# Normalised rows for a 3x3 convolution on ScalarE in two operations a row group instead of three, with the third tap row loaded column-shifted

## What was changed

The third tap row gets a tile of its own, `xlast`, one column wider than the image. The lower half of the partitions is loaded one column to the right, the upper half at column 0; the column that is left over on each side is filled once an image with the mean, which the normalisation turns into zero. One operation of 128 partitions by 257 columns then takes the place of the two operations of 64 partitions by 256 columns. Steps 1 and 2 of each four have one operation each, step 3 has none. The tile is followed in memory by the same tiles as before, 8 elements further on. The matmuls and what they read are the same.

```diff
-        xraw = carve(128, 2 * P * W).rearrange("p (a r w) -> p a r w", a=2, w=W)
+        xraw = carve(128, P * W).rearrange("p (r w) -> p r w", w=W)
+        xlast = carve(128, P * (W + 1)).rearrange("p (r w) -> p r w", w=W + 1)
...
                         top = 1 if isinstance(j, int) and j == 0 and dy == 0 else 0
-                        sp.dma_start(xraw[64 * half:64 * half + 64, a, top:P],
+                        rows = slice(64 * half, 64 * half + 64)
+                        to = xlast[rows, :, 1 - half:1 - half + W] if a else xraw[rows, top:P, :]
+                        sp.dma_start(to,
                                      sv[:, bass.ds(j * 8 + (dy + top), P - top), :]).then_inc(xp_done, 16)
...
-                    p0, p1, a, w0 = ((0, 128, 0, 1), (0, 64, 1, 1), (64, 128, 1, 0))[part]
-                    i = fn(ynorm[p0:p1, k, a, w0:w0 + W, :], xraw[p0:p1, a].rearrange("p r w -> p w r"),
-                           ACT.Identity, bias=shift[p0:p1], scale=cols[p0:p1, 23:24])
-                    if part == 2:
-                        i.then_inc(yp_done, 1)
+                    if part == 0:
+                        fn(ynorm[:, k, 0, 1:1 + W, :], xraw.rearrange("p r w -> p w r"), ACT.Identity, bias=shift,
+                           scale=cols[:, 23:24])
+                    else:
+                        fn(ynorm[:, k, 1, 0:1 + W, :], xlast.rearrange("p r w -> p w r"), ACT.Identity, bias=shift,
+                           scale=cols[:, 23:24]).then_inc(yp_done, 1)
...
-                        for part in range(3):
+                        for part in range(2):
                             normalise_rows(0, 0, part)
-                    if s % SBROW >= 1 and s < NSB - SBROW:
+                    if s % SBROW in (1, 2) and s < NSB - SBROW:
...
-                v.tensor_copy(xraw[0:64, 0, 0, :], mean[0:64].to_broadcast([64, W]))
+                v.tensor_copy(xraw[0:64, 0, :], mean[0:64].to_broadcast([64, W]))
+                v.tensor_copy(xlast[0:64, :, 0], mean[0:64].to_broadcast([64, P]))
+                v.tensor_copy(xlast[64:128, :, W], mean[64:128].to_broadcast([64, P]))
 
                 for k in range(2):
                     v.memset(ynorm[:, k, 0, 0:1, :], 0.0)
-                    v.memset(ynorm[:, k, 0, W + 1:W + 2, :], 0.0)
-                    v.memset(ynorm[0:64, k, 1, 0:1, :], 0.0)
-                    v.memset(ynorm[0:64, k, 1, W + 1:W + 2, :], 0.0)
-                    v.memset(ynorm[64:128, k, 1, W:W + 2, :], 0.0)
+                    v.memset(ynorm[:, k, :, W + 1:W + 2, :], 0.0)
```

More of the change, by code:

```diff
@@ L80, in build @@
         WORK = 12612
-        AREA = 45400
+        AREA = 45408
         arena = sb("arena", [128, AREA])
```

## What the kernel has to compute

```python
def _L1_conv_ref(x, w_hidden, w_dw, w_proj, fft_param, ...):
    hidden = jnp.einsum('bchw,oc->bohw', x, w_hidden)              # 64 -> 304 channels
    hdw = lax.conv_general_dilated(hidden, w_dw, window_strides=(1, 1), padding='SAME',
                                   dimension_numbers=('NCHW', 'OIHW', 'NCHW'), feature_group_count=E4)
    q, k, v, v_value = jnp.split(hdw, 4, axis=1)
    qf = jnp.fft.rfft2(_patch(q))
    ...
    return jnp.einsum('bchw,oc->bohw', cat, w_proj)

x = x + _L1_conv_ref(_gn(x), ...)      # x: (8, 64, 256, 256) float32
```

## Baseline

| | before |
|---|---|
| time, median of 3 | 26920.37 us (26919.9 to 26933.68) |
| profiled execution, its own time | 26918.7 us |
| span of its profile | 26916.9 us |
| mean granted TensorE clock | 0.966 |
| TensorE (PE) matmul busy | 24291.5 us (90%) |
| VectorE (DVE) busy | 22746.5 us (85%) |
| ScalarE (ACT) busy | 20295.8 us (75%) |
| GpSimd (POOL) busy | 5503.8 us (20%) |
| L880, the normalising operation | 768 times, 3094.7 us, 4031 ns each |
| ScalarE's idle time before L880 | 168.7 us |
| matmul L702, idle before it | 262.8 us, of which 250.3 us ended by L880 |
| share of L880 in the chain that ended last | 11% |

### Profiler output for the unedited kernel

The page is one execution under the profiler, slowest core; times in us unless marked ns, Lnnn a source line. Parts: engine busy times, 40 slices in busy tenths (PEclk is TensorE's granted clock), DMA queues, the critical chain, the costliest instruction groups (busy, mean ns, idle before and its releaser), DMA issues.

```text
span 26916.9 us, 372091 instructions
## 1 busy us (share of the span) xinstructions
PE 24291.5 (90%) x104762; PEld 15660.7 (58%) x104762; DVE 22746.5 (85%) x30521; ACT 20295.8 (75%) x32088; POOL 5503.8 (20%) x5124
## 2 busy tenths in 40 slices
PE   5799997999979999799997999979999799997999
PEld 2466654666446664466644666456664566645666
DVE  6788887888878888788887888878888788887888
ACT  3688866888668886688866888668886688866887
POOL 0222212222122221222212222122221222212222
PEclk9899998999989999899998999989999899998999
DMA  2222212222122221222213222132221322113221
GB/s 49 75 49 51 48 32 74 48 50 48 33 75 51 49 50 28 76 50 48 50 28 80 50 51 48 24 82 48 50 48 25 83 52 49 45 25 85 50 48 45
DMA packets 1187769, 1379.34 MB, mean 51 GB/s; under 512 B 52390, under 2 KB 1120530, under 8 KB 1121170
## 3 DMA queue, kind: packets, MB, share of 16 engines
q1 hardware_dynamic: 1187347, 1374.72, 21.7%
HBM read 1104.11 MB, written 270.34 MB: 51 GB/s over the span
## 4 chain that ended last, share of the span: by engine, by line
issue 33%; PE 29%; ACT 29%; POOL 2%; SPq 2%; DVE 2%; ACTq 1%; DMA 1%; POOLq 0%; DVEq 0%
ACT arena L880 11%; PE psum L681 6%; PE psum L682 6%; PE psum L702 6%; PE psum L739 4%; PE psum L719 3%; ACT arena L950 3%; ACT arena L898 3%; ACT arena L953 2%; ACT arena L952 2%; POOL arena L999 2%; PE psum L703 2%; ACT arena L890 2%; PE psum L748 1%; ACT arena L913 1%
## 5 line engine op out<-in xcount | busy, mean ns | idle before, releaser
L702 PE MATMUL psum<-WA,arena 128*128 128x304 f32 x24576 | 7078.8, 424 | 262.8 <-ACT arena L880 250.3
L702 PEld LDWEIGHTS psum<-WA,arena 128*128 128x128 f32 x24576 | 4593.4, 190 | 2148.5 <-issue 641.4
L1030 POOL TENSOR_SCALAR arena<-arena 128x12 f32<-128x12 f32 x1024 | 844.8, 825 | 13374.7 <-DVE arena L1422 13374.7
L880 ACT ACTIVATE arena<-arena,cols 64x2048 f32<-64x2048 f32 (+1 forms) x768 | 3094.7, 4031 | 168.7 <-DVE arena L1326 144.2
L1237 DVE SCALAR_TENSOR_TENSOR arena<-arena,tap_w 128x512 f32<-128x512 f32 x4096 | 3094.5, 756 | 145.4
L703 PE MATMUL psum<-WB,arena 128*128 128x304 f32 x8192 | 2767.2, 419 | 0.0
L739 PE MATMUL psum<-consts,arena 128*128 128x128 f32 (+1 forms) x12288 | 1819.0, 286 | 736.5 <-ACT arena L890 477.4
L913 ACT ACTIVATE arena<-arena 108x1824 f32<-108x1824 f32 x1024 | 1756.1, 1715 | 952.8 <-DVE arena L1335 952.8
L1045 POOL TENSOR_TENSOR arena<-arena 128x12 f32<-128x12 f32 x1024 | 2092.3, 2043 | 187.8 <-POOL arena L1042 187.8
L1335 DVE SCALAR_TENSOR_TENSOR arena<-arena 108x1824 f32<-108x1824 f32 x1024 | 2094.3, 2045 | 26.0 <-ACT arena L898 26.0
L949 ACT ACTIVATE arena<-psum 96x304 f32<-96x304 f32 x2048 | 860.2, 420 | 1659.3 <-PE psum L719 1633.9
(11 more groups left out here) (175 smaller groups left out, 44599.4 us busy)
## 6 DMA issues: line engine op xcount, KB each, us to landing
arena<-x_scratch SPq DMA_DIRECT2D x1016, 512.0 KB, 7.9
arena<-in_x SPq DMA_DIRECT2D x804, 512.0 KB, 6.4
x_scratch<-arena SPq DMA_DIRECT2D x256, 512.0 KB, 9.3
arena<-x_scratch SPq DMA_DIRECT2D x512, 256.0 KB, 3.9
out<-arena SPq DMA_DIRECT2D x512, 256.0 KB, 9.2
arena<-band_scratch SPq DMA_DIRECT2D x8, 1344.0 KB, 5.7
arena<-x_scratch SPq DMA_DIRECT2D x8, 448.0 KB, 4.7
band_scratch<-arena SPq DMA_DIRECT2D x1, 1344.0 KB, 4.9
```

Of the source, the lines that this page charges most:

```text
L702: mm(o, pixels(q, slice(0, 128), 0, dx), WA[:, dx, :], start=(dx == 0), stop=False)
L880: i = fn(ynorm[p0:p1, k, a, w0:w0 + W, :], xraw[p0:p1, a].rearrange("p r w -> p w r"), ACT.Identity, bias=shift[p0:p1], scale=cols[p0:p1, ...
```

## On the chip

Faster: a run takes 0.73% less time than it did.

| | before | after |
|---|---|---|
| median, 4 runs each | 26921.49 us | 26730.14 us (26714.67 to 26739.06) |
| ratio after / before, 95% interval | | 0.9927 [0.9914, 0.994] |
| span of the profile | 26916.9 us | 26737.3 us |
| ScalarE (ACT) busy | 20295.8 us | 19277.2 us |
| normalising operations, busy | 768, 3094.7 us | 512, 2089.8 us (1031.9 + 1057.9) |

The kernel is 191 us faster by the medians; the two profiled spans are 179.6 us apart, and that difference can be followed through the trace.

A forecast was written before the change was run, and what follows sets the result against it. The prediction took TensorE and ScalarE to set layer 1's steps by turns. It summed 134 us (third step) + 30 us (image starts) - 10 us (loads) = 154 us less, 26766 us, between 26690 and 26850 us.

The forecast's parts named there:

- TensorE and ScalarE set the steps by turns: Layer 1, steps of about 18.5 us: a normalising operation of 4.03 us lengthens its step by only 0.3 to 0.5 us.
- Its step should shrink from 18.76 to 18.22 us, 0.54 us: Layer 1, step losing the third operation: 0.54 us less in 31 row groups of each of 8 images, 134 us.
- The merged operation was to cost nothing: Layer 1, operation of 257 columns on 128 partitions: counted as nothing, since 128 and 64 partitions both took 4.04 us.
- One operation less before the first matmul of each image: Image start: one third of 11.38 us of normalising operations goes, 3.8 us an image, 30 us over 8 images.
- Loads of 1 KB pieces beside the last stores: Start of layer 1, beside layer 0's last stores: shifted loads cost 1 to 2 us an image, 10 us in all.
- The way to the slower side: Every image's start: shifted loads landing several times slower, 25 to 30 us more, ending near 26990 us; chance of slower 0.05.

## Looking back

### Why the prediction was right

The time came out at 26730 us where 26766 us (26690 to 26850) was forecast, and faster as forecast. The main cause of the outcome is the third normalising operation: it took 4.04 us of ScalarE in one step of four, of which 0.71 us reached the end of the step, and without it that step fell from 18.76 to 18.06 us. Over all images this is 178 us of the 180 us between the two profiles; all else nearly cancels. With a third operation put back into the changed kernel (on all partitions) the third step went to 18.62 us, layer 1 took 179.5 us more and the kernel 26896 us. The forecast was 154 us less, against 180 us between the profiles and 191 us between the medians. It came that near partly by luck: it had 44 us too little for the third step, and put at nothing the 22 us by which the second step grew.

Point by point:

- That TensorE and ScalarE set the steps by turns, so that most of an operation is hidden: right. Followed back from the end, the chain of waits runs through ScalarE's operation in the third step before (3.81 us of it), and after the change through TensorE's matmuls but for one evacuation (a copy of ScalarE's out of PSUM). The step is measured from one start of ScalarE's exponential to the next. In it ScalarE squares values that VectorE must have limited first. Without the operation ScalarE waits for VectorE until 6.49 us after the step's start, with it the squares start at 7.20 us; the difference, 0.71 us, passes unchanged to the evacuations (8.24 to 8.94 us) and to the step. Of about 1000 us that ScalarE saved, 832 us became waiting on VectorE.
- "Its step should shrink from 18.76 to 18.22 us, 0.54 us", 134 us in all: the mechanism was right, the size was not; 0.71 us and 178 us were measured. This is the term that was mis-sized. The base of 18.22 us was read from one step without an operation, and that one was the first step of the loop body. Over the whole run these steps last 18.07 us inside the body and 18.22 us at its beginning (18.06 and 18.22 us after the change). The step that loses its operation lies inside the body. Two row groups side by side would have shown it.
- The merged operation was to cost nothing since an operation on 128 partitions takes as long as one on 64: it took 4.14 us where the other took 4.04 us, and the second step grew by 0.09 us, 22 us in all. With the third tap row in a tile of 256 columns a row, the operation took 4.05 us and the step 18.51 us again. With 257 columns a row the median was 4.12 to 4.13 us even for 2048 elements, on 64 as on 128 partitions, so it is the distance between the rows, and hardly the 8 more elements.
- One operation less before the first matmul of each image, 30 us: right (11.53 to 7.75 us, 30.2 us).
- Loads of 1 KB pieces beside the last stores, 1 to 2 us an image: 0.47 us for the wait and 0.28 us for the two copies, 6 us in all instead of 10 us; the 0.47 us isn't clear of the scatter between kernels. In the pipeline the shifted loads cost nothing that shows: with the third tap row loaded without shift and gap all steps but the second kept their length within 0.01 us. Nor did the earlier start of the loads bring the gain: with the buffers given free one step later the kernel took 26743 us, its runs overlapping those of the changed kernel. The way to the slower side, loads that land several times slower, did not come: 8.7 us against 7.9 us.
- Not in the sum at all: 20 us gained where the loop is entered, and 21 us lost in layer 0, which the change does not touch. They cancelled. The two parts below show them.

The loss in layer 0 lies in one stage, the one in which ScalarE spreads the rows of the spatial gate and TensorE transposes them: 68.8 us before, 71.4 us after. The busy times of the engines in the first 60 us of that stage in image 1, with the granted clock behind them, of the kernel before:

```profile
core 0: us, PE busy (x) PEld busy (x) DVE busy (x) ACT busy (x) POOL busy (x), PEclk, DMA share, GB/s
...
4325.57:4385.57 60.00, 40.00 (x223) 27.61 (x224) 51.79 (x81) 48.14 (x84) 33.99 (x27) 0.88 0.27 53
```

and of the kernel after:

```profile
4299.99:4359.99 60.00, 41.90 (x217) 29.91 (x218) 50.65 (x78) 46.54 (x81) 33.10 (x26) 0.80 0.26 53
```

The granted clock is a mixture of both levels (1.2 and 2.4 GHz) there, 0.88 on the mean of the images before and 0.79 after, and fewer instructions come through in the same time. It isn't the addresses: the kernel before with all later tiles 32 bytes further on took 26921 us and 865.1 us for layer 0. In five traces of kernels with a full operation in the third step (the one before, the same with its tiles 32 bytes further on, and the changed kernel with the operation put back on all partitions, on the upper half and on the lower half) the stage took 68.7 to 69.1 us on the mean of the images; in the three without it (the changed kernel, the same with the third tap row loaded without shift and gap, and the same with the buffers given free one step later) 70.8 to 71.5 us. Single images don't keep to this: in the kernel with the third operation on partitions 0 to 63 two images took 71.2 and 71.4 us at a granted clock of 0.77 and 0.80, and in the one loaded without shift and gap one image took 66.4 us. There is one trace of each kernel, so that the third operation is what decides isn't shown, and why the clock is granted less there wasn't found.

The first eight steps of an image are written out ahead of the loop. The step with which the loop is then entered took 21.84 us before and 19.37 us after. Timeline of image 0 before:

```profile
1355.89 0.66 PE L739 MATMUL psum<-consts,arena 128*128 128x128 f32 x4 [1.85 <-DVE arena L1430]
...
1358.20 1.22 PE L681 MATMUL psum<-arena,GR 108*128 108x304 f32 x2
```

and after:

```profile
1351.53 0.66 PE L745 MATMUL psum<-consts,arena 128*128 128x128 f32 x4 [0.91 <-DVE arena L1436]
...
1353.64 0.68 PE L687 MATMUL psum<-arena,GR 108*128 108x304 f32 x2
```

Engine busy times of the 8 us around these rows, before and then after:

```profile
1354.00:1362.00 8.00, 5.62 (x24) 4.08 (x23) 6.60 (x9) 5.22 (x9) 0.00 (x0) 0.79 0.00 0
```

```profile
1349.00:1357.00 8.00, 6.56 (x36) 4.51 (x35) 7.33 (x10) 5.21 (x9) 0.00 (x0) 1.00 0.00 0
```

After a wait of 1.85 us TensorE's matmuls ran a while at about half speed (a pair in 1.22 us, granted clock 0.79 over 8 us, so partly at 1.2 GHz); after 0.91 us they ran at 0.68 us a pair, at 2.4 GHz throughout. With a third operation put back the interval was 22.6 to 23.0 us in all three forms (all partitions, upper half, lower half). So the third operation cost 2.5 us an image there before the change, and 3.2 to 3.6 us when put back; a longer wait and a slower clock went with it, and how much is due to each wasn't separated.

### What to carry to other kernels

The price of an operation on an engine that is not the bottleneck is what it moves the next release by, not its length (here 0.71 us for 4.04 us): take the distance between the same two marks with and without it, and make sure that the step taken as the base isn't the loop's first. Ask also which engine sets the step once the operation is gone; here it is TensorE, and what is saved beyond that becomes waiting. Merging two operations saves the whole of one only if the new layout is read as fast as the old, so time one such read. What is left free in a step (here 3.4 us of waiting on ScalarE in the third step) takes a small operation for nothing: the operation of 0.38 us changed the step by 0.01 us.

### What the runs showed of the hardware

- ScalarE's operation that reads a tile across its rows (1024 bytes from one element to the next) runs at about half the speed of one that reads along a row: 2048 elements in 4.04 us, against 1.80 us for 1824 elements. These are two different operations; no run has the same one both ways. The Trainium skill, in Advanced Engine Details and Errata, section SBUF Cachelines, says that accesses which fall into another line of 16 bytes each time pay a penalty; the trace agrees, with 1.97 ns an element against 0.99 ns. Rows 257 elements apart instead of 256 cost 2% more, 4.12 to 4.14 us against 4.04 to 4.05 us, alike on 64 and 128 partitions; why wasn't looked into.
- An operation of ScalarE on partitions 64 to 127 doesn't overlap with its neighbours on partitions from 0 on: it started 0.12 us later than the same on partitions 0 to 63, and the next one another 0.14 us later, 0.26 us a step. The Trainium skill, in Advanced Engine Details and Errata, section The Read-Write Bubble, states a gap between instructions of ScalarE and VectorE. By this trace's record, which decides here, an operation starts about 0.1 us before the one ahead has ended where both begin at partition 0 and ScalarE waits for no semaphore in between, and 0.02 us after it where the partitions change.
